# Cross-attention scores: one rest tile for all four query rounds, its first transposition moved ahead, denominators summed on VectorE

## The chip, the cores and the metric

One Trainium2 chip, all 8 of its cores. Each core computes one batch element with the same program; no core waits for another. The metric is the device time of the slowest core, in microseconds, median over runs. The engines of a core are TensorE (PE; its weight loads are listed as PEld), VectorE (DVE), ScalarE (ACT), GpSimd (POOL) and SyncE (SP, which issues all the DMAs here). They run their own instruction lists in order and meet at semaphores.

## The reference

Four layers follow each other: a cross-attention to a context of 1444 positions (L0), a self-attention with a cross-attention and a gated MLP (L1), and two memory layers (L2, L3). The change lies in L1's cross-attention, between its self-attention and its MLP:

```python
ci = rms_norm(hidden_states, ln_post_cross_w)      # 100 tokens
cq = heads(ci @ cq_w, NH, CHD)                     # 16 heads of 8
ckv = encoder_outputs @ ckv_w                      # 1444 positions
ck, cv = jnp.split(ckv, 2, axis=-1)
cctx = sdpa(cq, ck, cv, causal=False)              # softmax(q k / sqrt(8)) v
hidden_states = hidden_states + cctx @ cdense_w
```

So per core there are 16 heads x 100 queries = 1600 score rows over 1444 keys, a softmax over each row, and the product with the values.

## The kernel before, in words

**Tiling.** The 16 heads are taken in 4 rounds (`ROUNDS`) of 4 heads (`QUADS`). A round has 400 score rows (4 heads x 100 queries). The contraction has 128 rows: 32 (`HQ`) for each of the 4 heads of a round, which hold the key split into a high and a low part for precision (24 rows) and one row (`MAX_ROW`) for a correction. `kst` holds the stacked keys of each round, `qz` (seen flat as `qf`) the queries of each round, masked by head.

**Two passes over the scores.** A softmax needs the row maximum first. In the first pass the scores are computed with the query rows on the partitions: a *piece* (`s1_piece`) is one score tile of up to 128 rows by one of three column ranges (512, 512 and 420 of the 1444 keys), and VectorE takes its maximum along the row (`s1_max`). The pieces go through 3 PSUM banks in turn, so a piece waits for the maximum of the third piece before it. Three maxima of a row are reduced to one and negated into `negs`; TensorE transposes `negs` into bank 7 (`neg1`, `neg1_rest`), and VectorE adds the result into the correction row of `qf` (`neg1_out`, `neg1_rest_out`). In the second pass a *key tile* (`st1_tile`) is computed with 128 keys on the partitions and the 400 rows of a round along the free axis; the correction row has the maximum subtracted in the matmul itself. ScalarE takes the exponential (`p1_exp`), and the *value matmuls* (`pv1_tile`, 4 small ones for each of 12 key tiles of a round) sum values and denominators in bank 6. ScalarE copies that out per round (`pv1_out`), VectorE picks the values (`u1`), one small matmul per round with the selector `densel` spreads the denominators (`den1`), and a reciprocal and a product end the stage.

**The rests.** 400 rows are three full tiles of 128 and a rest of 16. Round 0's rest is a tile of its own (`(0, 3)` in `ROWS1`, 16 rows, three pieces). The rests of rounds 1 to 3 share one tile of 96 rows (`(None, 3)`), made by three accumulating matmuls per piece with `qrest`, a zeroed array into which Pool copies the three rests behind all its other work on the queries. With three full tiles for each of four rounds that is 14 tiles and 42 pieces, numbered in the order of `ROWS1`: round 0's four tiles (pieces 0 to 11), the rest tile (12 to 14), then rounds 1, 2, 3.

**Order.** All lists are written out by hand. TensorE issues pieces 0 to 11, each with a matmul that only keeps it warm (`keep_warm`), pieces 12 and 13, the transposition for round 0, piece 14, and then 12 steps of 4 key tiles; after each key tile come the pieces that `pieces_by` hands out (one per key tile, one more from the fifth on), and at the end of a step the value matmuls of the step before it. The transposition for the rest tile is in step 0, those of rounds 1, 2 and 3 in the steps of `NEG_STEP`. Key tiles use a ring of three banks as long as pieces need the other three, and six from tile `WIDE1` on. The first key tile of a round waits on `q_z`, the count of corrections added. Three of the denominators' matmuls stand behind the value matmuls of step 10, the last at the very end.

Of the kernel before, what the change touches and what calls it, by code (L numbers as in the profile page):

```python
# [16 lines left out]
ALU = mybir.AluOpType  # L17
# [50 lines left out]
WIDE1 = 27  # L68
# [4 lines left out]
ROWS1 = [(0, u) for u in range(FULL1 + 1)] + [(None, FULL1)] + [(r, u) for r in range(1, ROUNDS) for u in range(FULL1)]  # L73
PIECES1 = NP * len(ROWS1)
LAST1 = [NP * (FULL1 + 1) - 1] + [NP * (FULL1 + 2 + r * FULL1) - 1 for r in range(1, ROUNDS)]
# [7 lines left out]
NVEC = SIGNS + 3 + ROUNDS  # L83
# [5 lines left out]
def build_layers(nc, ins, out):  # L89
    ctx = ExitStack()  # L90
    with ctx:
# [68 lines left out]
        qrest = qr[:, 1, 1024:1024 + (ROUNDS - 1) * HQ * (ROUNDS - 1)].rearrange("p (r c) -> p r c", r=ROUNDS - 1)  # L160
# [38 lines left out]
        densel = flat[:, 8816:8816 + ROUNDS * P].rearrange("p (r n) -> p r n", r=ROUNDS)  # L199
# [6 lines left out]
        rden1 = xc[:, 1, :]  # L206

# [15 lines left out]
        def round_rows(r):  # L223
            return vec[:, SIGNS + 3 + r:SIGNS + 4 + r]

# [81 lines left out]
        def pieces_by(t):  # L307

            return min(PIECES1, AHEAD1 + t + 1 + min(1, max(t, 0) // 4))
# [86 lines left out]
        def _(pe):  # L396
# [302 lines left out]
            def s1_piece(n):  # L699

                r, u, j = piece1(n)
                k0, k1 = PIECES[j]
                if n == 0:
                    pe.wait_ge(b["q_z"], 1)
                    pe.wait_ge(load["kst0"], 16 * 3 * QUADS)
                elif r is None and j == 0:
                    pe.wait_ge(b["q_p"], 1 + 2 * ROUNDS)
                    for q in range(1, ROUNDS):
                        pe.wait_ge(load[f"kst{q}"], 16 * 3 * QUADS)
                wait(pe, b["smax"], n - NP + 1)  # L710
                if r is None:
                    for q in range(1, ROUNDS):
                        last = pe.matmul(ps[0:HQ * (ROUNDS - 1), j, 0:k1 - k0], qrest[:, q - 1, :], kst[:, q, k0:k1],
                                         start=q == 1, stop=q == ROUNDS - 1)
                else:
                    c0, c1 = u * P, min((u + 1) * P, QUADS * S)
                    last = pe.matmul(ps[0:c1 - c0, j, 0:k1 - k0], qf[:, r, c0:c1], kst[:, r, k0:k1], start=True, stop=True)  # L717
                last.then_inc(b["s_mm"], 1)
# [7 lines left out]
            def neg1(r):  # L726

                pe.wait_ge(b["nmax"], 1 if r == 0 else r + 2)
                if r == 0:
                    pe.wait_ge(fold_ok, 2)  # L730
                neg1_rows(0 if r == 0 else FULL1 + 2 + (r - 1) * FULL1, FULL1 + 1 if r == 0 else FULL1)

            def neg1_rest():

                pe.wait_ge(b["nmax"], 2)
                neg1_rows(FULL1 + 1, 1)

            def st1_tile(t):

                r, c = divmod(t, CHUNKS)  # L740
                kr, ks = chunk_rows(c), chunk_start(c)
                if c == 0:
                    pe.wait_ge(b["q_z"], 3 if r == 0 else r + 4)
                if t < WIDE1 + RING:
                    wait(pe, b["p_exp"], t - RING + 1)
                elif t < WIDE1 + 2 * RING:
                    pe.wait_ge(b["smax"], PIECES1)
                else:
                    pe.wait_ge(b["p_exp"], t - 2 * RING + 1)
                pe.matmul(ps[0:kr, bank1(t), 0:QUADS * S], kst[:, r, ks:ks + kr],  # L750
                          qz[:, r, :, :].rearrange("p g q -> p (g q)"), start=True, stop=True).then_inc(b["st_mm"], 1)
# [16 lines left out]
            def den1(r):  # L768

                pe.wait_ge(b["pv_cp"], r + 1)  # L770
                pe.matmul(ps[:, 7, 0:S], densel[:, r, :], csum[:, r, :], start=r == 0, stop=r == ROUNDS - 1)\
                  .then_inc(b["den_mm"], 1)
# [3 lines left out]
            for n in range(CHUNKS):  # L776
                s1_piece(n)
                keep_warm(1, 3)
            for n in range(CHUNKS, AHEAD1 - 1):
                s1_piece(n)  # L780
            neg1(0)
            s1_piece(AHEAD1 - 1)
            for p_ in range(STEPS1 + 1):
                if p_ < STEPS1:
                    for i in range(STEP1):
                        t = STEP1 * p_ + i
                        st1_tile(t)
                        for n in pieces1(t):
                            s1_piece(n)
                        if i == STEP1 - 2 and p_ == 0:  # L790
                            neg1_rest()
                        if i == STEP1 - 2 and p_ in NEG_STEP:
                            neg1(NEG_STEP[p_])
                if p_ > 0:
                    for t in range(STEP1 * (p_ - 1), STEP1 * p_):
                        pv1_tile(t)
                if p_ == STEPS1 - 2:
                    for r in range(ROUNDS - 1):
                        den1(r)
            den1(ROUNDS - 1)  # L800
# [350 lines left out]
        def _(dve):  # L1151
# [241 lines left out]
            def s1_max(n):  # L1393

                r, u, j = piece1(n)
                k0, k1 = PIECES[j]
                rows = HQ * (ROUNDS - 1) if r is None else REST1 if u == FULL1 else P
                dve.wait_ge(b["s_mm"], n + 1)
                dve.tensor_reduce(negmin3[0:rows, slot1(n), j:j + 1], ps[0:rows, j, 0:k1 - k0], AX.X, ALU.max)\  # L1399
                   .then_inc(b["smax"], 1)  # L1400
                if r is None and j == NP - 1:
                    dve.wait_ge(b["smax"], n + 1)
                    dve.tensor_reduce(negs[0:rows, FULL1 + 1, MAX_ROW:MAX_ROW + 1], negmin3[0:rows, REST_SLOT, :], AX.X, ALU.max,
                                      negate=True).then_inc(b["nmax"], 1)
                if n in LAST1:
                    first, count = n // NP - u, u + 1
                    if r == 0:
                        dve.wait_ge(b["made"], 2)
                    dve.wait_ge(b["smax"], n + 1)
                    dve.tensor_reduce(negs[:, first:first + count, MAX_ROW],  # L1410
                                      negmin3[:, QUADS * (r % 2):QUADS * (r % 2) + count, :], AX.X, ALU.max, negate=True)\
                       .then_inc(b["nmax"], 1)

            def neg1_out(r):

                dve.wait_ge(b["neg_t"], 1 if r == 0 else r + 2)
                w = QUADS * S if r == 0 else FULL1 * P
                dve.tensor_tensor(qf[0:HQ, r, 0:w], ps[0:HQ, 7, 0:w], qf[0:HQ, r, 0:w].bitcast(FP32), ALU.add)\
                   .then_inc(b["q_z"], 1)

            def neg1_rest_out():

                dve.wait_ge(b["neg_t"], 2)
                rest = ps[0:HQ, 7, 0:HQ * (ROUNDS - 1)].rearrange("p (r c) -> p r c", c=HQ)[:, :, 0:REST1]
                dve.tensor_tensor(qf[0:HQ, 1:ROUNDS, FULL1 * P:QUADS * S], rest,
                                  qf[0:HQ, 1:ROUNDS, FULL1 * P:QUADS * S].bitcast(FP32), ALU.add).then_inc(b["q_z"], 1)

            def u1(r):

                dve.wait_ge(b["pv_cp"], r + 1)  # L1430
                if r == 0:
                    dve.tensor_scalar(cT, csum[:, r, :], round_rows(r), None, ALU.mult).then_inc(b["u_ok"], 1)
                else:
                    dve.wait_ge(b["u_ok"], r)
                    dve.scalar_tensor_tensor(cT, csum[:, r, :], round_rows(r), cT, ALU.mult, ALU.add).then_inc(b["u_ok"], 1)

            for n in range(CHUNKS + 1):
                s1_max(n)
            neg1_out(0)
            for n in range(CHUNKS + 1, AHEAD1):  # L1440
                s1_max(n)
            for p_ in range(STEPS1):
                for i in range(STEP1):
                    for n in pieces1(STEP1 * p_ + i):
                        s1_max(n)
                    if i == STEP1 - 2 and p_ == 0:
                        neg1_rest_out()
# [5 lines left out]
            dve.wait_ge(b["den_mm"], ROUNDS)  # L1453
            chain(dve.reciprocal(rden1, ps[:, 7, 0:S]))
            dve.wait_ge(b["u_ok"], ROUNDS)
# [77 lines left out]
        def _(pool):  # L1533
# [71 lines left out]
            pool.wait_ge(b["q_p"], 3)  # L1605
            for r in range(1, ROUNDS):
                pool.tensor_tensor(qz[:, r, :, :], qfin[:, r, :].unsqueeze(1).to_broadcast([P, QUADS, S]),
                                   hmask4[:, :].unsqueeze(2).to_broadcast([P, QUADS, S]), ALU.mult).then_inc(b["q_p"], 1)
            pool.wait_ge(b["q_p"], 2 + ROUNDS)
            for r in range(1, ROUNDS):  # L1610
                pool.tensor_copy(qrest[:, r - 1, HQ * (r - 1):HQ * (r - 1) + REST1],
                                 qf[:, r, FULL1 * P:QUADS * S].bitcast(FP32)).then_inc(b["q_p"], 1)

# [24 lines left out]
def _constants():  # L1638
# [9 lines left out]
    row, col = np.arange(P)[:, None, None], np.arange(P)[None, None, :]  # L1648
    r = np.arange(ROUNDS)[None, :, None]
    densel = (row == col // HQ * HQ + np.where(r < ROUNDS // 2, HQ // 2, 0)) & (col % HQ // CHD1 == r)  # L1650
# [51 lines left out]
```

## Time and profile before

| | |
|---|---|
| median of 3 runs | 231.75 us (231.64 to 254.85) |
| the profiled execution, its own time | 232.13 us |
| its span on the slowest core (core 0) | 230.1 us |
| the other cores | 227.7 to 229.4 us |
| granted TensorE clock, mean by core | 0.994 to 0.998 |
| the stage that the change touches | about 139.9 to 181.5 us |

The span reaches from the first to the last instruction of a core. PE, PEld, DVE, ACT and POOL are the engines; a number such as L1399 is a line of the kernel. A row of the timeline gives a start, a duration, the engine and line, what it writes and reads with its shape, and how many like it are merged. In such a row matmuls that follow each other overlap, so a duration is longer than the pace. "idle before" and "<-" name how long an engine had nothing and what ended that.

### The profile page before, as it was taken

The page shows a single profiled execution, that of the slowest core. Times are in us where ns is not written, and L with a number is a line of the kernel's source. Part 1 is how long each engine was busy: PE and PEld are TensorE (multiplying, and loading weights), DVE is VectorE, ACT ScalarE, POOL GpSimd, SP SyncE. Part 2 cuts the span into 40 slices and gives each one's busy share as a digit, 9 for nine tenths or more (in the row PEclk, how much of TensorE's full clock was granted, in tenths as well). Part 3 has the DMA queues.
Part 4 walks back from the last instruction along what each step waited for, and adds up shares of the span by engine and source line. Part 5 has one row for each costly group of instructions (what it writes and reads, how often), then busy time and mean ns, then how long its engine had stood idle before and what let it go on. Part 6 is the DMA issues. An engine that isn't in the chain of part 4 may idle for free.

```text
span 230.1 us, 4362 instructions; the slowest of 8 cores (227.7 to 230.1 us)
## 1 busy us (share of the span) xinstructions
PE 215.1 (93%) x1698; PEld 176.7 (77%) x1698; DVE 132.9 (58%) x336; ACT 121.4 (53%) x265; POOL 34.4 (15%) x50
## 2 busy tenths in 40 slices
PE   7978989999999999999999999999999799989992
PEld 7966678879978968898995787557777599849581
DVE  0449976668679666404237829999940437044543
ACT  3453675637759954714463822066688532136663
POOL 3014920020000510091004005600000000000000
PEclk9999999999999999999999999999999999999999
DMA  5972699940000000113444434990000000000000
GB/s 141 278 163 51 240 362 333 316 168 1 0 3 0 0 3 0 29 39 58 72 71 68 66 59 136 312 287 3 3 3 3 1 0 4 0 0 3 0 0 18
DMA packets 9238, 18.95 MB, mean 82 GB/s; under 512 B 1946, under 2 KB 6402, under 8 KB 8706
## 3 DMA queue, kind: packets, MB, share of 16 engines
q1 hardware_dynamic: 9218, 18.68, 29.4%
q8 instruction: 13, 0.21, 0.4%
q14 instruction: 7, 0.06, 0.1%
HBM read 16.35 MB, written 0.10 MB: 72 GB/s over the span
## 4 chain that ended last, share of the span: by engine, by line
PE 66%; DVE 17%; DMA 5%; ACT 5%; issue 3%; POOL 2%; SPq 1%; DVEq 0%; POOLq 0%; ACTq 0%
PE ps L523 10%; PE ps L431 8%; PE ps L500 7%; PE ps L509 7%; DMA rawT<-in_ctxT 5%; PE ps L764 4%; PE ps L750 4%; DVE wide L1262 3%; PE ps L892 3%; PE ps L830 2%; PE ps L717 2%; PE ps L455 2%; PE ps L606 2%; PE ps L583 2%; PE ps L614 2%
## 5 line engine op out<-in xcount | busy, mean ns | idle before, releaser
L523 PE MATMUL ps<-pt,split 128*128 128x384 f32 (+5 forms) x144 | 35.9, 362 | 0.8 <-DVE pt L1283 0.8
L1006 ACT ACTIVATE pt<-ps 128x384 fp32r<-128x384 f32 (+5 forms) x48 | 23.6, 501 | 22.2 <-PE ps L509 22.1
L500 PE MATMUL ps<-split,qr 128*128 128x512 f32 (+3 forms) x117 | 32.2, 400 | 2.9 <-DVE qr L1242 1.5
L1283 DVE TENSOR_TENSOR pt<-ps,pt 128x384 fp32r<-128x384 f32 (+5 forms) x48 | 27.1, 569 | 11.7 <-ACT pt L1006 11.4
L1103 ACT ACTIVATE wide<-ps 128x400 f32<-128x400 f32 (+1 forms) x48 | 21.1, 505 | 15.8 <-PE ps L750 15.6
L1262 DVE CUSTOM_DVE_ANT_0 wide<-ps,bias 128x512 f32<-128x512 f32 (+3 forms) x39 | 24.6, 653 | 6.2 <-PE ps L500 6.2
L523 PEld LDWEIGHTS ps<-pt,split 128*128 128x128 f32 (+1 forms) x144 | 23.9, 189 | 4.6 <-DVE pt L1283 2.4
L509 PE MATMUL ps<-ident,wide 128*128 128x128 f32 (+1 forms) x156 | 25.0, 273 | 0.7 <-ACT wide L999 0.7
L1399 DVE TENSOR_REDUCE negmin<-ps 128x1 f32<-128x512 f32 (+5 forms) x42 | 24.9, 647 | 0.9 <-PE ps L717 0.8
L500 PEld LDWEIGHTS ps<-split,qr 128*128 128x128 f32 (+1 forms) x117 | 19.6, 185 | 6.9 <-DVE qr L1242 1.8
L509 PEld LDWEIGHTS ps<-ident,wide 128*128 128x128 f32 (+1 forms) x156 | 19.3, 137 | 5.3 <-issue 1.4
L999 ACT ACTIVATE wide<-wide,negmax 128x1444 f32<-128x1444 f32 (+1 forms) x13 | 19.5, 1497 | 5.9 <-DVE negmax L1267 5.7
L924 ACT ACT_TABLE_LOAD x16 | 20.5, 1283 | 1.0 <-PEq L1695 0.7
L455 PE MATMUL ps<-qr 128*128 128x512 f32 x50 | 16.7, 418 | 0.0
L717 PE MATMUL ps<-split,qr 128*128 128x512 f32 (+3 forms) x39 | 16.1, 413 | 0.1
L750 PE MATMUL ps<-qr,split 128*128 128x400 f32 (+1 forms) x48 | 15.7, 377 | 0.1
L717 PEld LDWEIGHTS ps<-split,qr 128*128 128x128 f32 (+1 forms) x39 | 7.0, 180 | 5.2 <-DVE negmin L1399 4.4
L764 PE MATMUL ps<-wide 128*32 128x100 f32 (+1 forms) x384 | 10.7, 252 | 0.0
L431 PEld LDWEIGHTS ps<-xe,early 128*128 128x128 f32 (+1 forms) x96 | 10.5, 180 | 0.2
L431 PE MATMUL ps<-xe,early 128*128 128x100 f32 (+1 forms) x96 | 10.6, 271 | 0.0
L764 PEld LDWEIGHTS ps<-wide 128*32 128x32 f32 (+1 forms) x384 | 8.1, 109 | 3.0 <-issue 1.5
L750 PEld LDWEIGHTS ps<-qr,split 128*128 128x128 f32 (+1 forms) x48 | 8.3, 182 | 2.3 <-issue 0.9
(222 smaller groups left out, 331.8 us busy)
## 6 DMA issues: line engine op xcount, KB each, us to landing
early<-in_gu SPq DMA_DIRECT2D x4, 688.0 KB, 9.7
early<-in_w SPq DMA_DIRECT2D x2, 1024.0 KB, 12.8
wqkv<-in_qkv SPq DMA_DIRECT2D x2, 768.0 KB, 15.8
split<-bias SPq DMA_DIRECT2D x32, 45.1 KB
early<-in_down SPq DMA_DIRECT2D x2, 640.0 KB, 11.8
early<-in_wq SPq DMA_DIRECT2D x1, 1024.0 KB, 6.1
early<-in_wo SPq DMA_DIRECT2D x1, 1024.0 KB, 9.5
wgate<-in_wgate SPq DMA_DIRECT2D x2, 512.0 KB, 10.1
```

The source lines that it names most:

```text
L431: last = pe.matmul(dst, w, v, start=n == 0, stop=n == len(ops) - 1)
L455: pe.matmul(ps[:, bank, :], qlo[:, 0:P], qlo[:, 0:512], start=True, stop=True)
L500: last = pe.matmul(dst, w[:, col:col + m], v[:, k0:k1], start=i == 0, stop=i == 2)
L509: last = pe.transpose(ps[0:chunk_rows(c), 3 + tt % RING, u * P:(u + 1) * P], wide[:, slot0(k, u), chunk_start(c):chunk_start(c) + chunk_ro ...
L523: last = pe.matmul(ps[:, 6, 0:w], lh[0:kr, c, :], rh[0:kr, tt % RING, 0:w], start=c == 0 and i == 0, stop=c == CHUNKS - 1 and i == 2)
L717: last = pe.matmul(ps[0:c1 - c0, j, 0:k1 - k0], qf[:, r, c0:c1], kst[:, r, k0:k1], start=True, stop=True)
L750: pe.matmul(ps[0:kr, bank1(t), 0:QUADS * S], kst[:, r, ks:ks + kr], qz[:, r, :, :].rearrange("p g q -> p (g q)"), start=True, stop=True).t ...
L764: last = pe.matmul(ps[HQ * g:HQ * (g + 1), 6, 0:S], cvx[0:kr, c, g, w:w + HQ], pt32[0:kr, t % RING1, g * S:(g + 1) * S], start=c == 0, sto ...
L1006: act.activation(pthi[0:kr, tt % RING, 0:w], ps[0:kr, 3 + tt % RING, 0:w], ACT.Copy).then_inc(a["pt_hi"], 1)
L1262: dve.tensor_tensor_reduce(out=wide[0:m, s, k0:k1], in0=ps[0:m, j, 0:k1 - k0], in1=bias[0:m, k0:k1], scale=-1.0, scalar=FMAX, op0=ALU.add, ...
L1283: dve.tensor_tensor(ptlo[0:kr, tt % RING, 0:w], ps[0:kr, 3 + tt % RING, 0:w], pthi[0:kr, tt % RING, 0:w].bitcast(FP32), ALU.subtract).then ...
L1399: dve.tensor_reduce(negmin3[0:rows, slot1(n), j:j + 1], ps[0:rows, j, 0:k1 - k0], AX.X, ALU.max)\
```

## The change

`ROWS1` loses round 0's own rest tile; the tile `(None, FULL1)` now holds the rests of all four rounds (128 rows, four accumulating matmuls per piece), and comes straight behind round 0's three full tiles: pieces 0 to 8 are round 0, 9 to 11 the rests, 39 in all. Pool makes the four rests with one `tensor_scalar` from `qfin` and the head mask, ahead of the products of rounds 1 to 3. TensorE transposes round 0's maxima behind piece 9 and the rest's behind piece 13, both ahead of the first key tile, which now waits for both additions (`r + 4`). `pieces_by` hands out three pieces in each step of four key tiles, and `WIDE1` moves from 27 to 33. The denominators of rounds 0 to 2 are added up on VectorE into `dens` (three more instructions in `u1`), so that `den1` is two matmuls in place of four. `NVEC` grows by the three columns that `den_rows` picks, which mark one row of each head's 32 for a round; `densel` shrinks to two selectors. The diff, its core:

```diff
@@ -65,14 +65,16 @@
 RING1 = 2 * STEP1
-WIDE1 = 27
+WIDE1 = 33
...
 REST1 = QUADS * S - FULL1 * P
-ROWS1 = [(0, u) for u in range(FULL1 + 1)] + [(None, FULL1)] + [(r, u) for r in range(1, ROUNDS) for u in range(FULL1)]
+ROWS1 = [(0, u) for u in range(FULL1)] + [(None, FULL1)] + [(r, u) for r in range(1, ROUNDS) for u in range(FULL1)]
 PIECES1 = NP * len(ROWS1)
-LAST1 = [NP * (FULL1 + 1) - 1] + [NP * (FULL1 + 2 + r * FULL1) - 1 for r in range(1, ROUNDS)]
+FIRST1 = [0] + [FULL1 + 1 + (r - 1) * FULL1 for r in range(1, ROUNDS)]
+LAST1 = [NP * (first + FULL1) - 1 for first in FIRST1]
+DEN_ROW = [HQ // 2 + r if r < ROUNDS // 2 else r - ROUNDS // 2 for r in range(ROUNDS)]
@@ -157,7 +159,8 @@
         qz = qr[:, 0, :].rearrange("p (r g q) -> p r g q", r=ROUNDS, g=QUADS)
-        qrest = qr[:, 1, 1024:1024 + (ROUNDS - 1) * HQ * (ROUNDS - 1)].rearrange("p (r c) -> p r c", r=ROUNDS - 1)
+        qrest = qr[:, 1, 960:960 + ROUNDS * P].rearrange("p (r c) -> p r c", r=ROUNDS)
+        qrest_own = qr[:, 1, 960:960 + ROUNDS * (P + HQ)].rearrange("p (r c) -> p r c", r=ROUNDS)
@@ -196,7 +199,7 @@
         cvx = flat[:, 6500:6500 + CHUNKS * QUADS * CVW].rearrange("p (c g d) -> p c g d", c=CHUNKS, g=QUADS)
-        densel = flat[:, 8816:8816 + ROUNDS * P].rearrange("p (r n) -> p r n", r=ROUNDS)
+        densel = flat[:, 8816:8816 + 2 * P].rearrange("p (r n) -> p r n", r=2)
@@ -204,6 +207,7 @@
         rden1 = xc[:, 1, :]
+        dens = outT[:, ROUNDS * S:(ROUNDS + 1) * S]
@@ -222,6 +226,9 @@
         def round_rows(r):
...
+
+        def den_rows(r):
+            return vec[:, SIGNS + 3 + ROUNDS + r:SIGNS + 4 + ROUNDS + r]
@@ -306,7 +313,7 @@
         def pieces_by(t):
-            return min(PIECES1, AHEAD1 + t + 1 + min(1, max(t, 0) // 4))
+            return min(PIECES1, AHEAD1 + NP * (t // STEP1) + min(NP, t % STEP1 + 1))
@@ -704,17 +711,19 @@
                 elif r is None and j == 0:
-                    pe.wait_ge(b["q_p"], 1 + 2 * ROUNDS)
+                    pe.wait_ge(b["q_p"], 4)
                     for q in range(1, ROUNDS):
                         pe.wait_ge(load[f"kst{q}"], 16 * 3 * QUADS)
+                elif r is not None and r > 0 and u == 0 and j == 0:
+                    pe.wait_ge(b["q_p"], 4 + r)
...
                 if r is None:
-                    for q in range(1, ROUNDS):
-                        last = pe.matmul(ps[0:HQ * (ROUNDS - 1), j, 0:k1 - k0], qrest[:, q - 1, :], kst[:, q, k0:k1],
-                                         start=q == 1, stop=q == ROUNDS - 1)
+                    for q in range(ROUNDS):
+                        last = pe.matmul(ps[:, j, 0:k1 - k0], qrest[:, q, :], kst[:, q, k0:k1],
+                                         start=q == 0, stop=q == ROUNDS - 1)
                 else:
-                    c0, c1 = u * P, min((u + 1) * P, QUADS * S)
-                    last = pe.matmul(ps[0:c1 - c0, j, 0:k1 - k0], qf[:, r, c0:c1], kst[:, r, k0:k1], start=True, stop=True)
+                    last = pe.matmul(ps[:, j, 0:k1 - k0], qf[:, r, u * P:(u + 1) * P], kst[:, r, k0:k1],
+                                     start=True, stop=True)
@@ -728,19 +737,19 @@
                     pe.wait_ge(fold_ok, 2)
-                neg1_rows(0 if r == 0 else FULL1 + 2 + (r - 1) * FULL1, FULL1 + 1 if r == 0 else FULL1)
+                neg1_rows(FIRST1[r], FULL1)
             def neg1_rest():
                 pe.wait_ge(b["nmax"], 2)
-                neg1_rows(FULL1 + 1, 1)
+                neg1_rows(FULL1, 1)
             def st1_tile(t):
...
                 if c == 0:
-                    pe.wait_ge(b["q_z"], 3 if r == 0 else r + 4)
+                    pe.wait_ge(b["q_z"], r + 4)
@@ -765,20 +774,26 @@
-            def den1(r):
-
-                pe.wait_ge(b["pv_cp"], r + 1)
-                pe.matmul(ps[:, 7, 0:S], densel[:, r, :], csum[:, r, :], start=r == 0, stop=r == ROUNDS - 1)\
-                  .then_inc(b["den_mm"], 1)
+            def den1(last):
+
+                if not last:
+                    pe.wait_ge(b["u_ok"], 2 * (ROUNDS - 1))
+                    pe.matmul(ps[:, 7, 0:S], densel[:, 0, :], dens, start=True, stop=False)
+                else:
+                    pe.wait_ge(b["pv_cp"], ROUNDS)
+                    pe.matmul(ps[:, 7, 0:S], densel[:, 1, :], csum[:, ROUNDS - 1, :], start=False, stop=True)\
+                      .then_inc(b["den_mm"], 1)
...
             cv_tile(2)
-            for n in range(CHUNKS):
+            for n in range(LAST1[0] + 1):
...
                 keep_warm(1, 3)
-            for n in range(CHUNKS, AHEAD1 - 1):
+            s1_piece(LAST1[0] + 1)
+            neg1(0)
+            for n in range(LAST1[0] + 2, AHEAD1 - 1):
                 s1_piece(n)
-            neg1(0)
+            neg1_rest()
@@ -787,17 +802,14 @@
                         for n in pieces1(t):
                             s1_piece(n)
-                        if i == STEP1 - 2 and p_ == 0:
-                            neg1_rest()
...
                     for t in range(STEP1 * (p_ - 1), STEP1 * p_):
...
                 if p_ == STEPS1 - 2:
-                    for r in range(ROUNDS - 1):
-                        den1(r)
-            den1(ROUNDS - 1)
+                    den1(False)
+            den1(True)
@@ -1394,16 +1406,15 @@
                 k0, k1 = PIECES[j]
-                rows = HQ * (ROUNDS - 1) if r is None else REST1 if u == FULL1 else P
                 dve.wait_ge(b["s_mm"], n + 1)
-                dve.tensor_reduce(negmin3[0:rows, slot1(n), j:j + 1], ps[0:rows, j, 0:k1 - k0], AX.X, ALU.max)\
+                dve.tensor_reduce(negmin3[:, slot1(n), j:j + 1], ps[:, j, 0:k1 - k0], AX.X, ALU.max)\
...
                     dve.wait_ge(b["smax"], n + 1)
-                    dve.tensor_reduce(negs[0:rows, FULL1 + 1, MAX_ROW:MAX_ROW + 1], negmin3[0:rows, REST_SLOT, :], AX.X, ALU.max,
+                    dve.tensor_reduce(negs[:, FULL1, MAX_ROW:MAX_ROW + 1], negmin3[:, REST_SLOT, :], AX.X, ALU.max,
...
                 if n in LAST1:
-                    first, count = n // NP - u, u + 1
+                    first, count = FIRST1[r], FULL1
@@ -1414,45 +1425,51 @@
             def neg1_out(r):
                 dve.wait_ge(b["neg_t"], 1 if r == 0 else r + 2)
-                w = QUADS * S if r == 0 else FULL1 * P
+                w = FULL1 * P
...
             def neg1_rest_out():
                 dve.wait_ge(b["neg_t"], 2)
-                rest = ps[0:HQ, 7, 0:HQ * (ROUNDS - 1)].rearrange("p (r c) -> p r c", c=HQ)[:, :, 0:REST1]
-                dve.tensor_tensor(qf[0:HQ, 1:ROUNDS, FULL1 * P:QUADS * S], rest,
-                                  qf[0:HQ, 1:ROUNDS, FULL1 * P:QUADS * S].bitcast(FP32), ALU.add).then_inc(b["q_z"], 1)
+                dve.wait_ge(b["q_p"], 3 + ROUNDS)
+                rest = ps[0:HQ, 7, 0:P].rearrange("p (r c) -> p r c", c=HQ)[:, :, 0:REST1]
+                dve.tensor_tensor(qf[0:HQ, :, FULL1 * P:QUADS * S], rest,
+                                  qf[0:HQ, :, FULL1 * P:QUADS * S].bitcast(FP32), ALU.add).then_inc(b["q_z"], 1)
             def u1(r):
...
                 if r == 0:
+                    dve.tensor_scalar(dens, csum[:, r, :], den_rows(r), None, ALU.mult).then_inc(b["u_ok"], 1)
...
                 else:
-                    dve.wait_ge(b["u_ok"], r)
+                    dve.wait_ge(b["u_ok"], 2 * r)
+                    if r < ROUNDS - 1:
+                        dve.scalar_tensor_tensor(dens, csum[:, r, :], den_rows(r), dens, ALU.mult, ALU.add)\
+                           .then_inc(b["u_ok"], 1)
...
-            for n in range(CHUNKS + 1):
+            for n in range(LAST1[0] + 2):
...
             neg1_out(0)
+            for n in range(LAST1[0] + 2, CHUNKS + 1):
+                s1_max(n)
+            neg1_rest_out()
             for n in range(CHUNKS + 1, AHEAD1):
...
             for p_ in range(STEPS1):
                 for i in range(STEP1):
                     for n in pieces1(STEP1 * p_ + i):
                         s1_max(n)
-                    if i == STEP1 - 2 and p_ == 0:
-                        neg1_rest_out()
...
             u1(ROUNDS - 1)
-            dve.wait_ge(b["den_mm"], ROUNDS)
+            dve.wait_ge(b["den_mm"], 1)
             chain(dve.reciprocal(rden1, ps[:, 7, 0:S]))
-            dve.wait_ge(b["u_ok"], ROUNDS)
+            dve.wait_ge(b["u_ok"], 2 * ROUNDS - 1)
@@ -1603,14 +1620,11 @@
             pool.wait_ge(b["q_p"], 3)
+            pool.tensor_scalar(qrest_own[:, :, 0:REST1], qfin[:, :, FULL1 * P - (QUADS - 1) * S:S],
+                               hmask4[:, QUADS - 1:QUADS], None, ALU.mult).then_inc(b["q_p"], 1)
             for r in range(1, ROUNDS):
...
                                    hmask4[:, :].unsqueeze(2).to_broadcast([P, QUADS, S]), ALU.mult).then_inc(b["q_p"], 1)
-            pool.wait_ge(b["q_p"], 2 + ROUNDS)
-            for r in range(1, ROUNDS):
-                pool.tensor_copy(qrest[:, r - 1, HQ * (r - 1):HQ * (r - 1) + REST1],
-                                 qf[:, r, FULL1 * P:QUADS * S].bitcast(FP32)).then_inc(b["q_p"], 1)
```

## Rows read from the trace of the kernel before

**Rows 1.** Part 1 of the page: engines, busy us (share of the span), instructions

```profile
PE 215.1 (93%) x1698; PEld 176.7 (77%) x1698; DVE 132.9 (58%) x336; ACT 121.4 (53%) x265; POOL 34.4 (15%) x50
```

**Rows 2.** Stretches: from:to us, length, busy time by engine, granted clock, DMA share, GB/s

```profile
149.25:154.43 5.18, 5.08 (x19) 2.81 (x19) 5.15 (x11) 3.53 (x8) 0.00 (x0) 1.00 1.02 318
154.43:168.14 13.71, 13.71 (x209) 10.45 (x212) 12.91 (x26) 8.65 (x21) 0.00 (x0) 1.00 0.04 12
```

**Rows 3.** Chain that ended last, in order of time: start us, us, what

```profile
154.50 0.82 PE ps L764 x32
...
161.06 0.38 PE ps L750
...
163.63 0.38 PE ps L750
...
166.60 0.43 PE ps L750
...
168.96 0.74 PE ps L750 x3
...
171.04 0.92 PE ps L750 x4
...
176.30 0.84 PE ps L771 x6
```

**Rows 4.** Line 717 (score pieces): TensorE idle ahead of it until, us, times

```profile
  DVE negmin L1399: 4.4, 16
```

**Rows 5.** Groups by line and shape, 139 to 169 us: busy, mean ns | idle before

```profile
L1399 DVE TENSOR_REDUCE negmin<-ps 128x1 f32<-128x512 f32 x24 | 15.5, 680 | 0.7 <-PE ps L717 0.6
...
L1399 DVE TENSOR_REDUCE negmin<-ps 128x1 f32<-128x420 f32 x12 | 7.0, 584 | 0.3 <-PE ps L717 0.3
...
L1599 POOL TENSOR_SCALAR big<-rbc,vec 128x300 fp32r<-128x300 f32 x1 | 1.0, 1046 | 14.9 <-DVE rbc L1389 14.9
...
L1611 POOL CAST qr<-qr 128x16 fp32r<-128x16 f32 x3 | 0.5, 196 | 0.1
```

**Rows 6.** Timeline, start of the stage and its end: start us, us, instructions

```profile
143.47 2.48 POOL L1607 TENSOR_TENSOR qr<-big,hmask 128x400 fp32r<-128x400 f32 x3
...
144.56 0.41 PE L717 MATMUL ps<-split,qr 128*16 128x512 f32 x1
...
145.52 1.77 DVE L1399 TENSOR_REDUCE negmin<-ps 16x1 f32<-16x512 f32 x3
...
146.54 1.62 PE L713 MATMUL ps<-split,qr 128*96 128x512 f32 x6 [0.28 <-POOL qr L1611]
...
147.40 0.17 DVE L1410 TENSOR_REDUCE diag<-negmin 128x4 f32<-128x12 f32 x1
...
149.25 0.45 PE L750 MATMUL ps<-qr,split 128*128 128x400 f32 x1
...
150.33 0.15 DVE L1403 TENSOR_REDUCE diag<-negmin 96x1 f32<-96x3 f32 x1
...
150.64 0.27 PE L723 MATMUL ps<-ident,diag 128*32 128x128 f32 x1
...
152.10 0.18 DVE L1425 TENSOR_TENSOR qr<-ps,qr 32x48 fp32r<-32x48 f32 x1
...
175.13 0.32 DVE L1435 SCALAR_TENSOR_TENSOR xc<-outT,vec,xc 128x100 f32<-128x100 f32 x1 [4.29 <-ACT outT L1108]
...
176.23 0.91 PE L771 MATMUL ps<-outT,wide 128*128 128x100 f32 x6
```

**Rows 7.** Timeline, the step in which round 2's correction is added

```profile
164.29 1.79 DVE L1399 TENSOR_REDUCE negmin<-ps 128x1 f32<-128x512 f32 x3
...
164.88 0.49 PE L723 MATMUL ps<-ident,diag 128*32 128x128 f32 x3
...
166.00 0.54 DVE L1418 TENSOR_TENSOR qr<-ps,qr 32x384 fp32r<-32x384 f32 x1
```

**Rows 8.** Stretches, as rows 2: one where TensorE has little to do

```profile
224.00:228.00 4.00, 1.76 (x13) 1.34 (x12) 1.88 (x9) 2.33 (x5) 0.00 (x0) 1.00 0.00 0
```

More of the change, by code:

```diff
@@ L82 @@
 SIGNS = 2 * len(VEC)
-NVEC = SIGNS + 3 + ROUNDS
+NVEC = SIGNS + 3 + ROUNDS + ROUNDS - 1
 VAR_BANK = [1, 1, 1, 1, 7, 4, 4]
@@ L1646, in _constants @@
     sign = np.where(d < HD1 // 2, f(-1), f(1))
-    row, col = np.arange(P)[:, None, None], np.arange(P)[None, None, :]
-    r = np.arange(ROUNDS)[None, :, None]
-    densel = (row == col // HQ * HQ + np.where(r < ROUNDS // 2, HQ // 2, 0)) & (col % HQ // CHD1 == r)
+    row, col = np.arange(P)[:, None], np.arange(P)[None, :]
+    picks = [(row == col // HQ * HQ + DEN_ROW[r]) & (col % HQ // CHD1 == r) for r in range(ROUNDS)]
+    densel = np.stack([np.any(picks[:-1], 0), picks[-1]], 1)
     return dict(
@@ L1672 @@
     marks = ([np.arange(P, dtype=f), q_lo, np.where(block_of == 2, f(-1), f(1))]
-             + [(block_of == r).astype(f) for r in range(ROUNDS)])
+             + [(block_of == r).astype(f) for r in range(ROUNDS)]
+             + [(np.arange(P) % HQ == DEN_ROW[r]).astype(f) for r in range(ROUNDS - 1)])
     shared = dict(
```

## Prediction

> **What bounds the kernel now.** I read the busy shares of the whole span first. TensorE's weight loads take 77% and VectorE 58% [rows 1], which seems to say that VectorE has room. The stretches by stage say otherwise. From the first key tile (149.25 us) to the first value matmul (154.43 us) VectorE is busy 5.15 of 5.18 us, with weight loads at 2.81; from there to 168.14 us it is TensorE that has no gap, 13.71 of 13.71 [rows 2]. The chain that ended last agrees: from the value matmuls at 154.50 us it is TensorE alone, back to back, to the end of the stage [rows 3]. Over the stage TensorE's loads for score pieces waited 4.4 us in 16 waits for the maxima of line 1399 [rows 4]. So there are three parts with different limits: a start-up chain up to the first key tile, a VectorE-bound stretch of 5.2 us, and a TensorE-bound loop of 25 us. Each part of the change has to be priced where it lands.
>
> **Three maxima fewer.** Round 0's rest of 16 rows had three maxima of its own, and they cost as much as full ones: 1.77 us for three with 16 rows [rows 6], where those with 128 rows take 0.68 us (512 columns) and 0.58 us (420) each [rows 5]. Consecutive ones overlap by some 0.07 us, so the pace is 0.60 and 0.50 us. TensorE's score matmuls stay 48: 39 single ones and 9 of the rest tile become 36 and 12.
>
> **The start, step by step.** The maximum of piece 9 starts at 145.52 us [rows 6], so that of piece 8 ends near 145.59. In the changed kernel piece 8 ends round 0, and the reduction into `negs` follows. Before, it began 0.11 us after the last maximum (147.29 to 147.40) and took 0.17 [rows 6]; so it would end at 145.87, against 147.57. From such a reduction to TensorE's transposition is 0.16 us (150.48 to 150.64, rows 6), three transpositions take 0.49 us, and the addition 0.54 [rows 7]: with 0.03 to start, done at 147.09. Before, the same addition was done just ahead of the first key tile at 149.25 [rows 6], so this step comes 2.1 us earlier.
>
> That is not the gain, because the first key tile now waits for the rest's addition too (`q_z` at 4, before 3), and the rest tile is queued around this. The matmuls of a rest piece follow each other at 0.24 us ((1.62 - 0.4) / 5 [rows 6]). Piece 9 starts at 144.56, where the 16-row piece started [rows 6]. Piece 10 is behind the three transpositions: 146.30, data at 147.46; VectorE idles 0.4 us there, then takes its maximum to 148.18. Piece 11's data come at 148.29, its maximum ends at 148.90, the rest's reduction at 149.16, its one transposition at 149.59. VectorE's queue has the maximum of piece 12 ahead of the rest's addition: 149.10 to 149.78. The addition for 64 columns is nearest the old one for 48, 0.18 us [rows 6]: 149.90. First key tile: 149.96 us, **0.71 us later** than 149.25.
>
> **The VectorE-bound stretch.** Up to the first value matmul there are eight key tiles and, by the new `pieces_by`, pieces 15 to 20 (before 15 to 23). Piece 20 needs the maximum of piece 17. At 149.83 VectorE begins on piece 13; five maxima at the pace above end at 149.83 + 0.6 + 0.5 + 0.6 + 0.6 + 0.57 = 152.70. Then piece 20 and the eighth key tile, 0.6 us with the waits: value matmuls at 153.30, **1.13 us earlier** than 154.43. The 0.71 us lost before is contained in this. A later first key tile would not shift it one for one, as pieces 13 and 14 are there for VectorE to work on.
>
> **The loop.** From here on both kernels have 18 pieces, 40 key tiles and three rounds' transpositions to go, so on a TensorE-bound path nothing is gained by VectorE's relief. A step of four key tiles with four pieces takes 2.57 us (161.06 to 163.63), one without pieces 0.92 + 0.82 = 1.74 [rows 3]; a piece is then (2.57 - 1.74) / 4 = 0.21, and a step with three 2.36. Two exceptions. (a) The step in which a round's correction is added is paced by VectorE's queue: three maxima from 164.29, the addition from 166.00, 0.54 us, then the next round's first key tile [rows 7]; 2.97 us in all (163.63 to 166.60 [rows 3]). That chain does not change, while TensorE's share falls from 2.57 + 0.33 = 2.90 to 2.69 (0.33 being three transpositions at (0.49 - 0.27) / 2 each [rows 6, 7]). So 0.28 us are lost in place of 0.07, for rounds 1 and 2: **+0.42**. Round 3's falls into a step with no pieces. (b) The step from 166.60 to 168.96 with two pieces took 2.36 where 1.74 + 2 x 0.21 = 2.16 would do: with pieces gone, three banks are too few, and the wider ring came only with the next. With `WIDE1` at 33 and pieces up to tile 30, no step is without pieces on the small ring for more than the one that holds round 3's transpositions: **-0.20**.
>
> **Denominators.** Three float32 matmuls (six passes, 0.84 us of the chain at 176.30 [rows 3]) become one. At 0.125 us a pass, between the (0.91 - 0.28) / 5 that the row's width leaves and 0.84 / 6 = 0.14, four passes fewer are **-0.50**. In exchange VectorE makes three more instructions, one in each of the rounds 0 to 2, at most 0.32 us each. Those of rounds 0 and 1 lie where it now has a fourth of its maxima less. That of round 2 is waited for: the existing addition starts at 175.13 [rows 6], so two end by 175.77, and TensorE comes to the matmul at 176.23, behind its value matmuls: 0.46 us of cover. Queued behind that matmul are the last key tiles and value matmuls; without the cover each 0.1 us late would delay them by as much, up to 0.32.
>
> **Pool.** One instruction over 64 elements in four blocks of 16 takes the place of three copies, and stands ahead of the products of rounds 1 to 3. Nothing of this shape is in the trace. Bounds: the 16-column copy, 0.20 us, and the 300-column scalar product, 1.05 us; I take 0.4, the line between the two at 64 columns being (1.05 - 0.20) x 48 / 284 + 0.20 = 0.34 [rows 5]. It begins at 143.47 and TensorE does not want it before 144.56 [rows 6]: up to 1.04 us it is free. The products behind it then end near 146.4, and the first user (piece 12) comes at 148.1. The larger zeroing of `qrest` lies in Pool's idle time 20 us earlier, and the larger `vec` and the halved `densel` change no transfer that is waited for.
>
> **Sum.** -1.13 + 0.42 - 0.20 - 0.50 = -1.41 us. On the profiled execution: span 230.1 to 228.7, time 232.13 to 230.7 (2.03 us lie around the span). The median of the runs is 231.75, so **230.3 us** is the forecast for the runs.
>
> **A rule against it.** The Trainium skill, Perfetto Trace Analysis, section Identifying the Most-Contended Engine, has one improve the engine with the highest occupancy, and for TensorE judge by the weight loads' share. Over the span that is TensorE, not VectorE (77% against 58%, rows 1 agree), and a change that leaves TensorE's score matmuls at 48 would bring only the denominators, -0.5 us: 231.25. The same page's next section says that the regime can change over time, and rows 2 show that it does. By the stage's rows the sum is 230.3.
>
> **Rivals.**
> - *Only the denominators* (0.22): the later first key tile and the two paced steps eat what the stretch gives. If VectorE runs dry behind piece 14 and the first value matmul comes only 0.2 us earlier: -0.2 + 0.42 - 0.20 - 0.50 = -0.5, so 231.3. For it: the loop is TensorE's [rows 3], and the first key tile comes later. Against it: 5.15 of 5.18 us [rows 2].
> - *More than the sum* (0.10): the two paced steps lose nothing, since VectorE enters them without a backlog, and the rest's addition gets in ahead of a maximum: -1.13 - 0.6 - 0.20 - 0.50 = -2.4, so 229.3.
> - *Slower, by TensorE's clock* (0.04): three keep-warm matmuls fall away and TensorE waits about 1 us in all between 145.5 and 150. If the granted clock fell to 1.2 GHz there, a step of three pieces would cost some 2.3 us more; more than 0.6 of such a step uses up the gain, two give 235.0. Against it: granted clock 1.00 even where TensorE was busy 1.76 of 4.00 us [rows 8]. The Trainium skill, TensorE: Matmul & The Clock Gate, section What's actually happening, has the slow clock as the default that activity lifts; by that it could happen, and this trace shows no such fall.
> - *Pool late* (0.02): each us over 1.04 delays the rest tile by one; at 2.4 us the gain is gone, at 3.4 the time is 232.7.
>
> **How the numbers follow.** The forecast (229.9 to 230.8) has 0.62. The range from 229.2 to 231.9 adds the small gain and most of the large one, and takes in 0.3 us of scatter of a median; about 0.1 is left out. A measurement of this kernel tells about 2% (4.6 us) from no change. Faster than 227.1 is in no case worked out here: 0.02. Slower than 236.4 needs the clock or Pool at their worst: 0.02. Within: 0.96.
>
> **What would show it.** The reduction of round 0 near 145.9 us instead of 147.6; the first key tile 0.5 to 0.9 us *later*, counted from the first score piece; 39 maxima; the first value matmul about 1.1 us earlier; steps of about 2.36 us, with two near 2.97; denominators at 0.35 us. I would be wrong if the first key tile came earlier, if the first value matmul did not move, if Pool's instruction took over 1.04 us, or if the clock left 1.00.

## The result and the profile after

The changed kernel takes 230.27 us (median of 15 runs, 229.83 to 231.56) against 232.08 for the kernel before, measured in the same sessions: a ratio of 0.9936, 95% interval 0.9916 to 0.9956. The ratio means 1.5 us less (1.0 to 1.9), clear of noise and under the 2% mark; the two medians alone lie 1.8 us apart. One run of the kernel before, 254.85 us, lies 10% above the others and is left out of the ratio as slow. 230.3 was forecast.

The profiled execution's slowest core is now core 7 and not core 0, and what lies ahead of the stage differs between cores by 2.0 to 2.5 us in either kernel. So times are counted from the first score piece of the same core: 139.88 us before (core 0), 139.30 after (core 7). The stage ends with ScalarE's last copy of the sums.

| us from the first score piece | before | after | change | forecast |
|---|---|---|---|---|
| reduction of round 0's maxima ends | 7.69 | 5.99 | -1.70 | -1.70 |
| first key tile | 9.37 | 9.86 | +0.49 | +0.71 |
| first value matmul | 14.55 | 13.22 | -1.33 | -1.13 |
| last copy of the sums | 39.75 | 38.41 | -1.34 | -1.41 |

The last row is the same on all cores: 39.7 to 39.8 before, 38.4 after. First the stretches of the changed kernel (length, busy time of PE, PEld, DVE, ACT and POOL, each with its number of instructions, granted clock, DMA share, GB/s). The second has the edges of the first of [rows 2], first key tile to first value matmul; the third runs on to the step with round 3's transpositions:

```profile
139.22:149.16 9.94, 9.21 (x41) 5.87 (x39) 9.12 (x20) 0.77 (x4) 6.95 (x9) 1.00 0.94 299
149.16:152.52 3.36, 3.36 (x15) 2.24 (x15) 3.36 (x7) 2.87 (x7) 0.00 (x0) 1.00 0.98 312
152.52:169.05 16.53, 16.08 (x274) 12.51 (x273) 13.36 (x26) 11.69 (x28) 0.00 (x0) 1.00 0.05 14
```

The third with the same edges in the kernel before:

```profile
154.43:168.96 14.53, 14.53 (x238) 11.12 (x237) 13.44 (x27) 9.36 (x22) 0.00 (x0) 1.00 0.04 11
```

(The changed kernel has six steps of four key tiles in it and the one before five, because a step now holds three pieces and not four. So the two lengths do not compare.)

The VectorE-bound stretch shrank from 5.18 us to 3.36, and VectorE is still busy in all of it. The DMA engines, with a share of 0.98, do not pace it: on core 1 their share is 0.58 in the same stretch, which takes 3.35 us. In the loop, where TensorE had no gap before, it now has 0.45 us of gaps, while VectorE has over 3 us. The start, from the timeline (start, length, idle time before and what ended it):

```profile
142.91 0.44 POOL L1623 TENSOR_SCALAR qr<-big,hmask 128x64 fp32r<-128x64 f32 x1
...
144.07 1.16 PE L722 MATMUL ps<-split,qr 128*128 128x512 f32 x4
145.13 0.16 DVE L1421 TENSOR_REDUCE diag<-negmin 128x3 f32<-128x9 f32 x1
...
145.35 0.50 PE L732 MATMUL ps<-ident,diag 128*32 128x128 f32 x3
...
145.61 1.95 PE L722 MATMUL ps<-split,qr 128*128 128x512 f32 x8
...
145.89 0.55 DVE L1429 TENSOR_TENSOR qr<-ps,qr 32x384 fp32r<-32x384 f32 x1
146.83 1.37 DVE L1410 TENSOR_REDUCE negmin<-ps 128x1 f32<-128x512 f32 x2 [0.39 <-PE ps L722]
...
148.23 0.16 DVE L1414 TENSOR_REDUCE diag<-negmin 128x1 f32<-128x3 f32 x1
...
148.90 0.20 DVE L1437 TENSOR_TENSOR qr<-ps,qr 32x64 fp32r<-32x64 f32 x1
...
149.16 0.46 PE L759 MATMUL ps<-qr,split 128*128 128x400 f32 x1 [0.24 <-DVE qr L1437]
```

Pool's instruction takes 0.44 us. The addition for round 0 starts at 145.89, and the first key tile only at 149.16: the rest tile's chain lies between, with VectorE idle 0.39 us for piece 10. The loop, from the chain that ended last (start, length, what), with the lines that answer to [rows 3]:

```profile
152.59 0.82 PE ps L773 x32
153.41 0.38 PE ps L759
...
155.85 0.46 DVE qr L1429
156.31 0.04 issue
156.35 0.45 PE ps L759
...
158.83 0.38 PE ps L759
...
161.23 0.38 PE ps L759
...
164.18 0.45 PE ps L759
...
169.05 0.73 PE ps L759 x3
169.79 0.33 PE ps L732 x3
170.11 0.38 PE ps L759
170.49 0.82 PE ps L773 x32
171.31 0.94 PE ps L759 x4
...
174.83 0.40 PE ps L781 x2
...
177.71 0.26 ACT outT L1120
```

A step without a correction takes 2.40 us (158.83 to 161.23). The two with one take 2.94 (153.41 to 156.35) and 2.95 (161.23 to 164.18), and the chain in them now goes through VectorE's addition; the step behind each is longer too, 2.48 us (156.35 to 158.83). In the step with round 3's transpositions the key tile behind them counts 0.38 in the chain, where one that does not wait counts 0.18 (the run with `WIDE1` at 30, below). The denominators are down from 0.84 to 0.40.

### The profile page after: what moved, and what is told of

Its sections match the earlier page's. It is cut to its first block, busy times and chain, and to the rows that moved or that the text cites. A ratio compares the mean times of both kernels' runs of the same rounds, so it can differ in the third digit from the quotient of the medians.

```text
span 228.2 us, 4348 instructions; the slowest of 8 cores (226.2 to 228.2 us)
## 1 busy us (share of the span) xinstructions
PE 213.2 (93%) x1690; PEld 176.7 (77%) x1690; DVE 130.9 (57%) x336; ACT 121.3 (53%) x265; POOL 34.9 (15%) x48
## 4 chain that ended last, share of the span: by engine, by line
PE 67%; DVE 17%; DMA 5%; ACT 5%; issue 2%; SPq 1%; POOL 1%; DVEq 0%; ACTq 0%; POOLq 0%
PE ps L530 10%; PE ps L438 9%; PE ps L507 7%; PE ps L516 7%; DMA ident<-in_ident 5%; PE ps L759 4%; DVE negmin L1410 4%; PE ps L773 4%; DVE wide L1274 3%; PE ps L904 3%; PE ps L842 3%; PE ps L462 2%; PE ps L725 2%; PE ps L613 2%; PE ps L590 2%
## 5 line engine op out<-in xcount | busy, mean ns | idle before, releaser
L507 PE MATMUL ps<-split,qr 128*128 128x512 f32 (+3 forms) x117 | 32.2, 399 | 2.2 <-DVE negmin L1274 1.6
L1295 DVE TENSOR_TENSOR pt<-ps,pt 128x384 fp32r<-128x384 f32 (+5 forms) x48 | 27.1, 570 | 11.7 <-ACT pt L1018 11.4
L1410 DVE TENSOR_REDUCE negmin<-ps 128x1 f32<-128x512 f32 (+1 forms) x39 | 23.2, 649 | 3.8 <-PE ps L725 3.3
L507 PEld LDWEIGHTS ps<-split,qr 128*128 128x128 f32 (+1 forms) x117 | 19.6, 185 | 6.1 <-issue 2.9
L462 PE MATMUL ps<-qr 128*128 128x512 f32 x47 | 15.6, 421 | 0.0
L725 PE MATMUL ps<-split,qr 128*128 128x512 f32 (+1 forms) x36 | 14.4, 405 | 0.0
L725 PEld LDWEIGHTS ps<-split,qr 128*128 128x128 f32 x36 | 6.8, 188 | 3.0 <-DVE negmin L1410 2.0
```

The lines of the kernel that those rows point to most:

```text
L507: last = pe.matmul(dst, w[:, col:col + m], v[:, k0:k1], start=i == 0, stop=i == 2)
L725: last = pe.matmul(ps[:, j, 0:k1 - k0], qf[:, r, u * P:(u + 1) * P], kst[:, r, k0:k1], start=True, stop=True)
L1295: dve.tensor_tensor(ptlo[0:kr, tt % RING, 0:w], ps[0:kr, 3 + tt % RING, 0:w], pthi[0:kr, tt % RING, 0:w].bitcast(FP32), ALU.subtract).then ...
L1410: dve.tensor_reduce(negmin3[:, slot1(n), j:j + 1], ps[:, j, 0:k1 - k0], AX.X, ALU.max)\
```

## The experiments

All are edits of the changed kernel and are measured by the stage, which came out alike on all cores to 0.1 us unless said otherwise. The first six were each run once, so the eight cores of that run are all the evidence there is; the last was run six times.

**VectorE's maxima.**

```diff
+                if 12 <= n < 15:
+                    dve.tensor_reduce(den[:, n - 12:n - 11], ps[:, j, 0:k1 - k0], AX.X, ALU.max)
                 dve.tensor_reduce(negmin3[:, slot1(n), j:j + 1], ps[:, j, 0:k1 - k0], AX.X, ALU.max)\
                    .then_inc(b["smax"], 1)
```

> The changed kernel with three VectorE maxima more: each of pieces 12 to 14 has its maximum taken twice, the first time into an unused column. TensorE's work stays. Measure: the stage, from the first score piece to the last copy of the sums, 38.4 us on every core of the changed kernel and 39.7 before. Theory (up to the first value matmul the stage goes by VectorE's queue): three maxima at a pace of 0.60, 0.60 and 0.50 us, so the first value matmul comes 1.5 to 1.7 us later and the stage is 39.9 to 40.1. Rival (only the denominators count, TensorE is the bound): the first value matmul moves by less than 0.4 us and the stage stays at or under 38.8.

On five of the eight cores the first value matmul came at 14.9 us and the stage took 40.1: +1.7 for three maxima, as the theory has it. On the other three it took 41.0 to 41.3. The stretches of such a core (core 1) show why (same columns as above):

```profile
148.00:150.00 2.00, 1.14 (x5) 0.69 (x5) 2.00 (x5) 0.18 (x1) 0.00 (x0) 1.00 1.01 305
150.00:151.00 1.00, 0.67 (x4) 0.30 (x2) 1.00 (x3) 0.74 (x2) 0.00 (x0) 1.00 0.78 245
151.00:152.00 1.00, 0.67 (x3) 0.46 (x2) 1.00 (x2) 0.50 (x1) 0.00 (x0) 0.73 1.09 387
152.00:153.00 1.00, 1.00 (x4) 0.98 (x4) 1.00 (x3) 0.37 (x1) 0.00 (x0) 0.50 0.72 243
153.00:154.00 1.00, 1.00 (x4) 0.81 (x4) 0.79 (x2) 0.81 (x3) 0.00 (x0) 0.50 0.03 10
```

A core that took 40.1 us (core 7, about 1 us earlier at every point) for comparison:

```profile
148.00:150.00 2.00, 1.32 (x5) 0.78 (x5) 2.00 (x6) 0.92 (x2) 0.00 (x0) 1.00 0.87 297
150.00:151.00 1.00, 0.67 (x4) 0.45 (x3) 1.00 (x2) 0.51 (x1) 0.00 (x0) 1.00 0.16 52
151.00:152.00 1.00, 1.00 (x6) 0.59 (x5) 1.00 (x3) 0.78 (x2) 0.00 (x0) 1.00 0.00 0
```

On both TensorE had waited for VectorE; on core 1 its granted clock then fell to 0.50, that is 1.2 GHz. The 1.7 us are VectorE's price; the further 0.9 to 1.2 us are the clock's.

**The denominators.**

```diff
+                    for _ in range(2):
+                        pe.matmul(ps[:, 7, 0:S], densel[:, 0, :], dens, start=True, stop=True)
                     pe.matmul(ps[:, 7, 0:S], densel[:, 0, :], dens, start=True, stop=False)
```

> The changed kernel with two float32 matmuls more ahead of the first denominator matmul, whose results are overwritten: three in place of one, as before. Theory (they stand on TensorE's chain): the stage grows by 0.40 to 0.50 us, from 38.4 to 38.8 or 38.9. Rival (hidden behind ScalarE's exponentials, which at that point follow each other with little gap): under 0.15.

The stage took 38.8 to 38.9 us. In the chain of core 7 the three matmuls take 0.62 + 0.22 us where one takes 0.40:

```profile
173.74 0.62 PE ps L782 x4
174.36 0.22 PE ps L783 x2
174.59 0.78 PE ps L759 x4
```

So this part of the change is worth 0.44 us, all of it on the path. (This profiled execution's own time, 233.19 us, is set by core 6, where the stage itself is the usual 38.8 and the first score piece came 3 us late, so it says nothing of the edit.)

**Pool's place.**

```diff
-            pool.tensor_scalar(qrest_own[:, :, 0:REST1], qfin[:, :, FULL1 * P - (QUADS - 1) * S:S],
-                               hmask4[:, QUADS - 1:QUADS], None, ALU.mult).then_inc(b["q_p"], 1)
             for r in range(1, ROUNDS):
...
+            pool.tensor_scalar(qrest_own[:, :, 0:REST1], qfin[:, :, FULL1 * P - (QUADS - 1) * S:S],
+                               hmask4[:, QUADS - 1:QUADS], None, ALU.mult).then_inc(b["q_p"], 1)
```

(The counts that TensorE waits for follow.)

> The changed kernel with Pool's one instruction for the rests put behind the products of rounds 1 to 3, where the three copies were. It then ends about 2.5 us later, at some 6.6 us after the first score piece in place of 4.05, and TensorE wants it at 4.74. Theory (piece 9 has only 0.7 us of cover, and the first transposition is queued behind it): piece 9 starts 1.8 to 1.9 us later, the first key tile 1.5 to 1.9 us later, and the stage is 39.8 to 40.3, so the whole gain is gone. Rival (the start has slack, since the first key tile was late anyway): the stage under 39.0.

Cores 4, 5 and 7 took 39.9 us, inside the theory's range: the first key tile came at 11.4 us, 1.5 later, as VectorE could use part of the pause. The other five took 41.4 to 41.5. The same pause of TensorE, on core 4 and on core 0, by stretches:

```profile
142.00:144.00 2.00, 0.38 (x2) 0.00 (x0) 1.49 (x4) 0.00 (x0) 2.00 (x4) 1.00 1.00 358
144.00:146.00 2.00, 1.85 (x10) 1.46 (x11) 0.62 (x2) 0.00 (x0) 1.25 (x3) 1.00 0.90 280
146.00:148.00 2.00, 1.89 (x9) 1.30 (x7) 1.80 (x4) 0.00 (x0) 0.00 (x0) 1.00 1.07 334
```

```profile
142.00:144.00 2.00, 0.30 (x2) 0.00 (x0) 1.41 (x4) 0.00 (x0) 2.00 (x4) 1.00 1.04 385
144.00:146.00 2.00, 1.94 (x8) 1.40 (x9) 0.47 (x1) 0.00 (x0) 1.16 (x3) 0.71 0.92 309
146.00:148.00 2.00, 2.00 (x7) 1.59 (x7) 0.84 (x3) 0.00 (x0) 0.00 (x0) 0.50 1.00 324
```

Both cores waited 1.8 us for Pool. One kept its clock, the other did not, and lost 1.6 us more with the same program. So Pool's one instruction ahead of the products is what lets the rest tile come early at all. A pause of 1.8 us there costs 1.5 us where the clock holds and 3.1 where it falls.

**The first transposition.**

```diff
-            s1_piece(LAST1[0] + 1)
+            for n in range(LAST1[0] + 1, LAST1[0] + 4):
+                s1_piece(n)
             neg1(0)
-            for n in range(LAST1[0] + 2, AHEAD1 - 1):
+            for n in range(LAST1[0] + 4, AHEAD1 - 1):
                 s1_piece(n)
...
                 pe.wait_ge(b["nmax"], 2)
+                pe.wait_ge(b["q_z"], 3)
                 neg1_rows(FULL1, 1)
```

(VectorE's list is moved to match. The last addition makes the rest's transposition wait for round 0's addition.)

> The changed kernel with the first transposition (round 0) behind the three pieces of the rest tile instead of behind the first of them, and its addition behind their maxima; the rest's transposition then also waits for that addition, as both use one bank. Theory (the first key tile waits for the rest's correction anyway, so what the early transposition does is to hold pieces 10 and 11 back, with VectorE idle 0.4 us): first key tile 0 to 0.3 us earlier, stage 38.1 to 38.4. Rival (the early transposition is what brings the gain): the first key tile and the stage come 0.5 us later or more.

First key tile at 9.7 us, stage 38.2 to 38.3: 0.15 us *shorter*. The twelve matmuls of the rest tile then follow each other without the transpositions among them (2.88 us in core 2's chain; in the changed kernel's timeline above the last eight begin 1.54 us after the first four and take 1.95, so 3.49), so the rest's correction is ready sooner, and that is the later of the two that the first key tile waits for. From core 2's chain, and the rest's transposition from its timeline:

```profile
143.82 2.88 PE ps L722 x12
...
147.43 0.54 DVE qr L1431
...
148.74 0.45 PE ps L760
```

```profile
148.11 0.27 PE L732 MATMUL ps<-ident,diag 128*32 128x128 f32 x1 [0.64 <-DVE qr L1431]
```

Of the 0.6 us that the twelve matmuls save only 0.15 is left: the rest's transposition now waits for round 0's addition (L1431), which takes VectorE 0.54 us. The early transposition, at 6.05 us after the first score piece where the kernel before has 8.12, brings nothing by itself: at 7.48, as here, it costs nothing.

**The paced steps and the ring.** Two edits, each alone:

```diff
-                        if i == STEP1 - 2 and p_ in NEG_STEP:
+                        if i == STEP1 - 3 and p_ in NEG_STEP:
```

(on TensorE and on VectorE), and

```diff
-WIDE1 = 33
+WIDE1 = 30
```

> The changed kernel with the transposition and the addition of rounds 1, 2 and 3 one key tile earlier in their step (behind its second key tile and piece in place of its third). Theory (two steps of 2.95 us are paced by VectorE's queue, three maxima and then the addition, where TensorE needs some 2.73): with the third maximum behind the addition these steps take 2.70 to 2.80, and the stage goes from 38.4 to 37.9 to 38.1. Rival (the wait moves to the next step's pieces, whose maxima are then late): the steps shorter, the following ones longer by as much, stage 38.3 to 38.5.

> The changed kernel with WIDE1 at 30 in place of 33: key tiles take the three banks of the pieces from tile 33 on, not 36. Theory (the key tile behind round 3's transpositions waits 0.2 us for an exponential because three banks are too few, as a key tile did before): that step goes from 2.26 to 2.06 us and the stage from 38.4 to 38.2. Rival (ScalarE's pace is what is short, and the wait reappears in a later step): 38.4, within 0.05.

The first: stage 37.8 to 37.9, a gain up to 0.1 us larger than expected. In core 0's chain the step of round 1 takes 2.73 us (153.26 to 155.99), TensorE alone, and the next one begins with a key tile of 0.38 us where one that had waited counted 0.45. So of the 0.28 us for each correction 0.21 lies in the step itself and 0.07 in the next:

```profile
153.26 0.38 PE ps L759
...
154.29 0.33 PE ps L732 x3
...
155.99 0.38 PE ps L759
```

The second: stage 38.2 to 38.3. In core 3's chain the step of round 3 goes from 2.26 us to 2.09, with the key tile behind the transpositions at 0.18:

```profile
169.06 0.75 PE ps L759 x3
169.81 0.33 PE ps L732 x3
170.14 0.18 PE ps L759
170.32 0.82 PE ps L773 x32
171.15 0.93 PE ps L759 x4
```

Neither wait came back later.

**All three edits together** (first transposition late, the others early, `WIDE1` at 30):

> The changed kernel with three edits together: the first transposition behind the rest tile's pieces, those of rounds 1 to 3 one key tile earlier, and WIDE1 at 30. Theory: the three add up, -0.15, -0.45 and -0.2, so the stage is 37.5 to 37.8 and the runs come to 0.990 of the kernel before (229.5 us where that has 231.8). Rival (one of them only shifts a wait): stage 38.0 or more, ratio 0.993 as without the edits.

Stage 37.4 to 37.5 us, and 229.31 us over the runs (229.03 to 229.68) against 231.91: a ratio of 0.9881, interval 0.9856 to 0.9907. The stage is up to 0.1 us shorter than the least that was expected. By the ratio that is 2.8 us faster than the kernel before; against the changed kernel, which was not run beside it, the medians differ by about 1 us and the stage by 0.9. The single edits (-0.15, -0.55, -0.2) add up to -0.9 us too.

## Why the prediction was right, point by point

- *Three limits in one stage.* Right, and shown from both sides: three maxima more cost 1.7 us in the stretch that the stretches call VectorE's, and a matmul's time in the loop counts in full. Judged by the shares of the whole span the change would have given 231.25; the rows by stretch decided otherwise, and the gain of 1.33 us by the first value matmul agrees with them. The Trainium skill, Perfetto Trace Analysis, section Identifying the Most-Contended Engine, has the engine with the highest occupancy optimized first; over this span that reading did not hold.
- *The start.* The reduction of round 0 came to the hundredth. The first key tile was forecast 0.22 us too late. Two small terms add up: piece 10 began 6.31 us after the first score piece and not 6.42, and the rest's reduction (148.23) followed its last maximum (146.83 + 1.37 = 148.20) by 0.03 us, where I had put 0.09 (148.90 to 149.16, less 0.17).
- *The stretch.* Forecast 153.30 - 149.96 = 3.34 us, measured 3.36. So the whole error of the -1.13 is the 0.22 us of the start.
- *The paced steps.* Forecast 2.97, measured 2.94 and 2.95. I had 0.28 us lost in each; the edit that frees them gives back 0.55 for both. Steps without a correction were forecast at 2.36 and measured 2.39 to 2.48.
- *The ring (-0.20).* This step failed. It said that with `WIDE1` at 33 only the step with round 3's transpositions would be without pieces on the small ring, and put the loss in that step at nothing, without a reason. The wait of 0.2 us was not removed, it moved into just this step (2.26 us, before 2.08), and only `WIDE1` at 30 removes it (2.09). The time of the transpositions is not enough cover for the exponential, for which the key tile's weight load waits 0.25 us.
- *The denominators.* Forecast -0.50, measured 0.84 to 0.40 in the chain and 0.40 to 0.50 by the experiment. The cover of the added instructions held: the second of round 2 starts at 173.91 and takes 0.32, TensorE comes to its matmul at 174.76.
- *Pool.* Forecast 0.4 us and free, measured 0.44 and free.
- *The sum.* -1.41 forecast, -1.34 measured in the stage: +0.20 from the ring, +0.06 from the denominators and -0.20 from the start almost cancel. That they do is luck, and so is part of the 230.27 against 230.3: the forecast started from 231.75, the median of three runs, and over 15 runs the kernel before came to 232.08, from where -1.41 would have given 230.7. The other 0.15 us of the runs' 1.5 lies inside their interval.
- *Rivals.* That only the denominators count fell with the run that adds three maxima. That the gain is larger, with the paced steps at no loss, was not this kernel; the kernel with the three edits comes to that rival's time, 229.3, with the paced steps freed but the rest's addition not moved ahead. The slow clock did not come in the traced execution of the changed kernel (1.00 in every stretch above), but its mechanism is real: the runs on VectorE's maxima and on Pool's place show it. And it may touch this kernel too. In two of its 15 runs (231.56 and 231.41 us, some 1.2 us above the rest) one core alone, the slowest, had a mean granted clock of 0.986, as the cores with the fall in the run on Pool's place had 0.985 to 0.987; all other cores of the 15 runs had 0.991 or more, and so had those of the kernel before in every run that lists them. Without a trace of these two runs, where the clock fell is not shown. So 0.04 for this rival fits the median, but not every run.

## What to carry to other kernels

Price an edit in the stretch where it lands, not by an engine's share of the span: VectorE, busy for 57% of the span, set the pace of one stretch of 3.4 us and of two steps behind it, and had over 3 us of gaps in the rest of the loop. When a step waits for two things, moving one of them early buys nothing until the other is early too; look which comes last and give that one the queue. After an engine has been relieved, look at what its order of work still paces: here one addition queued behind one maximum cost 0.28 us twice, and moving it cost nothing.

## What was not expected of the hardware

The same pause of TensorE, in the same program and the same execution, let the granted clock fall to 0.50 on some cores and not on others: with 1.76 to 1.78 us of waiting on five of eight (Pool's place), with waits of 0.3 to 0.8 us in a row on three of eight (VectorE's maxima). In the first case the fall came 0.04 to 0.93 us after work had begun again; in the second it came on two cores in work behind a wait and on one in a wait. It cost 1.6 us and 0.9 to 1.2 us. The Trainium skill, TensorE: Matmul & The Clock Gate, section What's actually happening, has the slow clock as the default that activity lifts; these traces agree as far as the clock fell only behind waits of TensorE (and at the end of the span, where it had little left to do). What decides between two cores with equal pauses stays open; it was not tried.
